# Attention scores from upper and lower halves: three single-pass rounds in four row groups in place of two fp32 passes

## The chip, the cores and the metric

The kernel runs on all 8 cores of one Trainium2 chip, each core with two of the 16 graphs and a copy of the weights; nothing is exchanged between cores. The metric is the device time in microseconds of the slowest core. Engines are named as in the profile: PE (matrix products; PEld its weight loads), DVE (vector), ACT (activations), POOL (GpSimd) and SP (it issues the DMAs).

## What is computed

Two attention layers over 512 nodes with 384 features, 12 heads of 32 features, each with a residual and a layer norm behind it.

```python
# layer 0
q, k, v = x @ Wq.T, x @ Wk.T, x @ Wv.T + bv            # split into 12 heads of 32
scores  = einsum('bqhd,bkhd->bhqk', q, k) * 384 ** -0.5 + 2 * adj
x = layernorm(x + (softmax(scores) @ v) @ Wo.T + bo)
# layer 1
q, k, v = x @ Wq + bq, x @ Wk + bk, x @ Wv + bv
scores  = q @ k / sqrt(32) + beta * adj, and -9e15 where adj is 0
x = layernorm(x + softmax(scores) @ v)
```

## The kernel before

A unit is one graph in one layer; a core does four of them: (0,0), (0,1), (1,0), (1,1). A unit has 12 waves, one for each group g of four heads (3 of them) and each chunk c of 128 queries (4 of them). A wave has four slots, one for each head, so a unit has 48 slots and the program 48 waves and 192 slots.

For each slot the engines do this. PE multiplies q of the head's 128 queries (32 rows by 128 columns, the weights) with k of the head (32 rows by 512 columns) into one of four PSUM banks `ps_s[:, h]`: L695. The four heads of a wave lie in the four groups of 32 rows of PE. DVE adds the bias, negates and takes the row's minimum (`maxima`, L883), ACT takes the exponential with its row sum (L799). PE turns the result in four 128x128 transposes (`turn`, L703); ACT or DVE copies it out (L808, L914, which slot is whose stands in the table `ON_DVE`). Once in eight slots PE multiplies the turned probabilities with v (`weigh_values`, L719, 32 records).

Each engine runs its own program in order. In slot s PE scores the wave that is four slots ahead if s is a multiple of 4 (`score`), turns slot s, and then does its side jobs; DVE does `maxima` of slot s+4, its turned copy of slot s, and then its part of the jobs that PE ended in slot s-1; ACT does the jobs of slot s-1, the turned copy and the exponential of slot s+4. Head h of a wave has to wait until DVE has read the same bank for the wave before (`maxed`): there are four banks and one wave fills all of them. Where PE waits below for "the fourth head" it waits for DVE's maximum of the fourth head of the wave before.

The side jobs are the projections and the transposes of other stages, placed by hand in the table `SCHEDULES`. The ones of interest are "q" and "k": nine products of 512 columns (L608), upper and lower halves of the input and the weights, in a bank of `ps_work`. Three for each of four units, so 24 such jobs. ACT copies the result to `q_sb` or `k_sb` (L783 with the bias of layer 1, L785 without); DVE has no part in it. The score products read `q_sb` and `k_sb` as fp32, which PE does in two passes: the profile has 384 records of L695 for 192 products. A "half" is a value rounded to the single-pass format fp32r (upper), or what is left of it (lower).

Of the kernel before, what the change touches and what calls it, by code (L numbers as in the profile page):

```python
# [135 lines left out]
def two_layer_graph_attention(nc, x, x_turned, adj, wq0, wk0, wv0, bv0, wo0, bo0,  # L136
                              wq1, bq1, wk1, bk1, wv1, bv1, beta, out):
    with ExitStack() as ctx:
# [31 lines left out]
        q_sb = sb("q_sb", [G, N])  # L170
        k_sb = sb("k_sb", [G, N])
# [59 lines left out]
        job_hi = {kind: signal(f"{kind}_hi_out", *per_job[kind]) for kind in "x"}  # L231
# [60 lines left out]
        def last_jobs():  # L292

            return [("n", LAST, i) for i in range(C // 2, C)]

# [305 lines left out]
        def _(pe):  # L601
# [151 lines left out]
        def _(act):  # L753
# [6 lines left out]
            def job(kind, unit, i):  # L760
# [18 lines left out]
                before, to, col = unit.before(), *{"q": (q_sb, bq_col), "k": (k_sb, bk_col)}[kind]  # L779
                if scored.begun(before, GH * C * (i + 1)):  # L780
                    act.wait_ge(scored.sem, scored.at(before, GH * C * (i + 1)))
                if unit.layer:
                    done = act.activation(to[:, i, :], ps_job, ACT.Identity, bias=col[:, i:i + 1])  # L783
                else:
                    done = act.activation(to[:, i, :], ps_job, ACT.Copy)  # L785
                done.then_inc(job_out[kind].sem, 1)
# [72 lines left out]
        def _(dve):  # L859
# [61 lines left out]
            def job(kind, unit, i):  # L921

                if kind in "vqk":
                    return
                ps_job = seat(kind, unit, i)
                if kind == "x":
                    dve.wait_ge(job_hi[kind].sem, job_hi[kind].at(unit, i + 1))
                    dve.tensor_tensor(xT_lo[:, i, :], ps_job, xT_hi[:, i, :].bitcast(F32),
                                      ALU.subtract).then_inc(job_out[kind].sem, 1)
# [128 lines left out]
```

## Time and profile before

| | |
|---|---|
| median of 3 runs | 352.25 us (350.36 to 352.64) |
| the profiled execution | 352.45 us; span of its slowest core 350.7 us |
| spans of the 8 cores | 345.8 to 350.7 us, granted clock 0.968 to 0.988 |
| PE busy | 320.6 us (91%), 2424 products |
| PE weight loads busy | 217.4 us (62%) |
| ACT busy | 248.6 us (71%) |
| DVE busy | 214.9 us (61%) |
| POOL busy | 107.3 us (31%) |

A row of the profile names engine, line, operation, output and inputs, shape, and the number of instructions (x). PE's products are pipelined: a record lasts longer than the time until the next one may start, so that the distance between starts is what PE is held for. PE's busy share therefore says that something is in flight, not that no product waits.

### The profile page before, as it was taken

To read this page: it belongs to the slowest core of one execution; us is meant where nothing else is said; L and a number is where in the kernel's file an instruction comes from. 1 tells how busy PE (TensorE), PEld (TensorE's weight loads), DVE (VectorE), ACT (ScalarE), POOL (GpSimd) and SP (SyncE) were. 2 spreads that over 40 slices of the span, in tenths; PEclk is the share of its full clock that TensorE was granted. 3 is DMA by queue.
4 is the path that set the end of the run, shared out by engine and by line. 5 is a ranking of instruction groups with operands and counts; after the bars stand their busy time and mean duration, and the time that the engine had idled before them with its cause. 6 is when DMAs were issued, how large, how long until landed. Compare 5 with 4: busy or idle time off the path is not lost.

```text
span 350.7 us, 6952 instructions; the slowest of 8 cores (345.8 to 350.7 us)
## 1 busy us (share of the span) xinstructions
PE 320.6 (91%) x2424; PEld 217.4 (62%) x2424; DVE 214.9 (61%) x596; ACT 248.6 (71%) x604; POOL 107.3 (31%) x84
## 2 busy tenths in 40 slices
PE   1789999999998999969999899999999999999980
PEld 0438776667675758537786575854776656656550
DVE  2242546837447458797345856597345977676775
ACT  4246679986977894766786768588667797887760
POOL 0480059511213765184015224011302532100021
PEclk9999999999999999998999999999999999999996
DMA  6970007001020012010010200000001000010002
GB/s 176 225 207 28 3 1 240 3 0 62 3 68 0 8 62 69 2 62 2 0 62 0 64 0 2 0 2 1 2 1 62 2 0 3 1 63 28 2 3 90
DMA packets 10226, 14.08 MB, mean 40 GB/s; under 512 B 1488, under 2 KB 7376, under 8 KB 10192
## 3 DMA queue, kind: packets, MB, share of 16 engines
q1 hardware_dynamic: 10192, 13.64, 12.8%
q8 instruction: 20, 0.33, 0.4%
q14 instruction: 14, 0.11, 0.1%
HBM read 12.06 MB, written 1.57 MB: 39 GB/s over the span
## 4 chain that ended last, share of the span: by engine, by line
PE 78%; DVE 7%; issue 5%; ACT 3%; DMA 3%; POOL 2%; SPq 1%; POOLq 0%; DVEq 0%; ACTq 0%
PE ps_work L608 26%; PE ps_work L703 22%; PE ps_s L695 17%; PE ps_work L719 11%; DMA probsT<-in_L_gnn_Wv_dram 3%; DVE minus_s L883 2%; ACT minus_s L799 1%; DVE x_rows L967 1%; DVE probsT L914 1%; ACT probsT L808 1%; POOL v_sb L541 1%; PE ps_work L666 1%; POOL x_rows L518 1%; POOL scratch L530 1%; DVE live_row L901 0%
## 5 line engine op out<-in xcount | busy, mean ns | idle before, releaser
L883 DVE CUSTOM_DVE_ANT_0 minus_s<-ps_s,bias 128x512 f32<-128x512 f32 x192 | 125.5, 684 | 65.1 <-PE ps_s L695 48.4
L799 ACT ACTIVATE minus_s<-minus_s,minus_max 128x512 f32<-128x512 f32 x192 | 137.8, 720 | 12.1 <-DVE minus_max L883 11.9
L703 PEld LDWEIGHTS ps_work<-ident,minus_s 128*128 128x128 f32 x768 | 87.0, 142 | 53.0 <-issue 35.9
L808 ACT ACTIVATE probsT<-ps_work 128x512 f32<-128x512 f32 x137 | 81.7, 597 | 50.4 <-PE ps_work L703 50.0
L703 PE MATMUL ps_work<-ident,minus_s 128*128 128x128 f32 x768 | 110.5, 281 | 2.9 <-DVE probsT L914 1.3
L695 PE MATMUL ps_s<-k_sb,q_sb 32*128 32x512 f32 x384 | 75.6, 667 | 3.0 <-DVE minus_max L883 2.0
L914 DVE COPY probsT<-ps_work 128x512 f32<-128x512 f32 x55 | 37.8, 688 | 47.9 <-PE ps_work L703 47.9
L719 PE MATMUL ps_work<-probsT,v_sb 128*32 128x256 f32 x768 | 46.4, 382 | 0.8 <-issue 0.8
L695 PEld LDWEIGHTS ps_s<-k_sb,q_sb 32*128 32x128 f32 x384 | 23.9, 190 | 24.9 <-DVE minus_max L883 14.6
L799 ACT ACTIVATION_READ_ACCUMULATOR minus_s<-minus_s,minus_max 128x1 f32 x192 | 37.7, 196 | 0.0
L719 PEld LDWEIGHTS ps_work<-probsT,v_sb 128*32 128x32 f32 x768 | 22.7, 109 | 17.1 <-issue 4.7
L499 POOL TENSOR_SCALAR bias<-raw 128x512 f32<-128x512 f32 x8 | 15.4, 1923 | 54.9 <-DMA raw<-in_adj_dram 34.7
L541 POOL TENSOR_TENSOR v_sb<-scratch,bv_row 128x512 f32<-128x512 f32 x12 | 15.4, 1301 | 51.7 <-ACT scratch L774 28.9
L608 PE MATMUL ps_work<-xT_hi,w_hi 128*128 128x512 f32 x69 | 22.3, 432 | 1.8 <-ACT q_sb L785 1.7
L608 PE MATMUL ps_work<-xT_lo,w_hi 128*128 128x512 f32 x69 | 23.2, 419 | 0.0
L608 PE MATMUL ps_work<-xT_hi,w_lo 128*128 128x512 f32 x69 | 20.4, 405 | 0.0
L518 POOL TENSOR_TENSOR x_rows<-scratch,x_rows 128x384 f32<-128x384 f32 x6 | 6.0, 1003 | 43.9 <-DVE scratch L937 43.8
L497 POOL TENSOR_TENSOR bias<-raw 128x512 f32<-128x512 f32 x8 | 8.2, 1039 | 35.0 <-DVE minus_max L883 24.8
L883 DVE DVE_READ_ACCUMULATOR2_ANT minus_max<- 128x1 f32 x192 | 15.8, 82 | 0.0
L608 PE MATMUL ps_work<-w_lo,xT_hi 128*128 128x384 f32 x48 | 15.4, 376 | 0.0
L608 PEld LDWEIGHTS ps_work<-xT_hi,w_lo 128*128 128x128 f32 x69 | 13.4, 195 | 2.8
L608 PEld LDWEIGHTS ps_work<-xT_lo,w_hi 128*128 128x128 f32 x69 | 13.4, 195 | 2.7
(81 smaller groups left out, 292.2 us busy)
## 6 DMA issues: line engine op xcount, KB each, us to landing
raw<-in_adj_dram SPq DMA_DIRECT2D x8, 512.0 KB, 3.6
x_rows<-in_x_dram SPq DMA_DIRECT2D x2, 768.0 KB, 10.0
out_dram<-x_rows SPq DMA_DIRECT2D x8, 192.0 KB, 1.9
probsT<-in_x_turned_dram SPq DMA_DIRECT2D x3, 256.0 KB, 5.6
scratch<-in_x_turned_dram SPq DMA_DIRECT2D x1, 768.0 KB, 4.6
probsT<-in_L_gnn_Wv_dram SPq DMA_DIRECT2D x1, 576.0 KB, 9.5
x_rows<-in_L_gnn_Wo_dram SPq DMA_DIRECT2D x1, 576.0 KB, 8.0
raw<-in_L_gnn_Wv_dram SPq DMA_DIRECT2D x1, 576.0 KB, 4.6
```

The source lines that it names most:

```text
L497: pool.tensor_tensor(to, raw_rows, raw_rows, ALU.add).then_inc(bias_out.sem, 1)
L499: pool.tensor_scalar(to, raw_rows, 0.0, MASKED, ALU.is_le, ALU.mult).then_inc(bias_masked.sem, 1)
L518: pool.tensor_tensor(rows[:, c, :], out_rows[:, c, :], rows[:, c, :], ALU.add)\
L541: pool.tensor_tensor(v_sb[:, g], v_new[:, :, cols], bv_row[:, unit.layer, None, cols].to_broadcast([P, C, P]), ALU.add).then_inc(v_placed. ...
L608: mm = pe.matmul(ps, s(t), m(t), start=(k == 0), stop=(k == len(terms) - 1))
L695: pe.matmul(ps_s[:, h, :], q_sb[rows, g, P * c:P * c + P], k_sb[rows, g, :], start=True, stop=True, tile_position=(HD * h, 0)).then_inc(sc ...
L703: mm = pe.transpose(to[:, P * kc:P * kc + P], probs[:, t // GH % HELD, t % GH, P * kc:P * kc + P], ident[:])
L719: mm = pe.matmul(to[HD * h:HD * h + HD, HALF * half:HALF * half + HALF], v_sb[:, g, kc, HD * h:HD * h + HD], probsT[:, b % 2, h, kc, :], s ...
L799: act.activation(probs[:, t // GH % HELD, h, :], minus_s[:, t // GH % HELD, h, :], ACT.Exp, bias=minus_max[:, b % RING, c, h:h + 1], scale ...
L808: act.activation(probsT[:, b % 2, h, :, P * c:P * c + P], seat("t", unit, t).rearrange("p (c q) -> p c q", c=C), ACT.Copy).then_inc(turned ...
L883: dve.tensor_tensor_reduce(minus_s[:, t // GH % HELD, h, :], ps_s[:, h, :], bias[:, 2 * half + c, :], -1.0, BIG, ALU.add, ALU.min, minus_m ...
L914: dve.tensor_copy(probsT[:, b % 2, h, :, P * c:P * c + P], seat("t", unit, t).rearrange("p (c q) -> p c q", c=C)).then_inc(turned_out_dve. ...
```

## The change

The copies of q and k are split into two halves as the other operands are: ACT writes the upper one, DVE subtracts it from the PSUM value and writes the lower one. Both lie in a new tile `qk` with two slots that groups take in turn (before, each of the three groups had its own place). `score` goes through the wave three times: upper times upper in all four heads, lower q times upper k, upper q times lower k, all summed in the same four banks. `scored` is raised in the third round. The two waits of a wave (q and k are there; the banks are free) stand ahead of the first round; since k's and q's `job_out` is now raised by DVE, the score waits for DVE's lower half, and so does the next user of the job's bank.

```diff
-        q_sb = sb("q_sb", [G, N])
-        k_sb = sb("k_sb", [G, N])
+        qk = sb("qk", [2, 4, N], F32R)
...
-                for h in range(GH):
-                    t, rows = GH * wave + h, slice(HD * h, HD * h + HD)
-                    if maxed.begun(unit, t - GH + 1):
-                        pe.wait_ge(maxed.sem, maxed.at(unit, t - GH + 1))
-                    pe.matmul(ps_s[:, h, :], q_sb[rows, g, P * c:P * c + P], k_sb[rows, g, :], start=True,
-                              stop=True, tile_position=(HD * h, 0)).then_inc(scored.sem, 1)
+                parts = qk_parts(unit, g)
+                for term, (i, j) in enumerate(((0, 0), (1, 0), (0, 1))):
+                    for h in range(GH):
+                        t, rows = GH * wave + h, slice(HD * h, HD * h + HD)
+                        if term == 0 and maxed.begun(unit, t - GH + 1):
+                            pe.wait_ge(maxed.sem, maxed.at(unit, t - GH + 1))
+                        mm = pe.matmul(ps_s[:, h, :], parts["q"][i][rows, P * c:P * c + P], parts["k"][j][rows],
+                                       start=(term == 0), stop=(term == 2), tile_position=(HD * h, 0))
+                        if term == 2:
+                            mm.then_inc(scored.sem, 1)
...
# ACT, the jobs "q" and "k"
-                if scored.begun(before, GH * C * (i + 1)):
-                    act.wait_ge(scored.sem, scored.at(before, GH * C * (i + 1)))
+                covered_unit, covered = two_groups_before(unit, i)
+                if scored.begun(covered_unit, GH * C * (covered + 1)):
+                    act.wait_ge(scored.sem, scored.at(covered_unit, GH * C * (covered + 1)))
+                hi = qk_parts(unit, i)[kind][0]
...
-                done.then_inc(job_out[kind].sem, 1)
+                done.then_inc(job_hi[kind].sem, 1)
...
# DVE, the jobs "q" and "k"
-                if kind in "vqk":
+                if kind == "v":
                     return
...
                     dve.wait_ge(job_hi[kind].sem, job_hi[kind].at(unit, i + 1))
...
+                    if kind in "qk" and unit.layer:
+                        col = (bq_col if kind == "q" else bk_col)[:, i:i + 1]
+                        done = dve.scalar_tensor_tensor(lo, ps_job, col, hi.bitcast(F32), ALU.add, ALU.subtract)
+                    else:
+                        done = dve.tensor_tensor(lo, ps_job, hi.bitcast(F32), ALU.subtract)
+                    done.then_inc(job_out[kind].sem, 1)
```

How the program of two engines reads before and after, at one place each. First PE, around the score of unit (0,0) in its slot 20. Before:

```order
L703 MATMUL ps_work<-ident,minus_s 128x128 x3
L695 MATMUL ps_s<-k_sb,q_sb 128x512 [waits maxed] x4
L703 MATMUL ps_work<-ident,minus_s 128x128 [waits expd,k_out]
```

After the change:

```order
L715 MATMUL ps_work<-ident,minus_s 128x128 x3
L705 MATMUL ps_s<-qk 128x512 [waits maxed] x4
L705 MATMUL ps_s<-qk 128x512 x8
L715 MATMUL ps_work<-ident,minus_s 128x128 [waits expd,k_out]
```

Four fp32 products with a wait on `maxed` each have become four with such a wait and eight without one behind them; the transposes behind it still wait for `k_out`, which DVE now raises.

Second DVE, in slots 16 to 20 of unit (0,0), around the job "k" of group 2, whose products PE ends in slot 16. Before:

```order
L883 ISA minus_s,minus_max<-ps_s,bias 128x512 [waits scored]
L883 ISA minus_max 128x1
L883 ISA minus_s,minus_max<-ps_s,bias 128x512 [waits scored]
L883 ISA minus_max 128x1
L883 ISA minus_s,minus_max<-ps_s,bias 128x512 [waits scored]
L883 ISA minus_max 128x1
L899 RECIPROCAL rinv<-sums 128x2x4 [waits expd]
```

After the change:

```order
L897 ISA minus_s,minus_max<-ps_s,bias 128x512 [waits scored]
L897 ISA minus_max 128x1
L947 TENSOR_TENSOR qk<-ps_work,qk 128x512 [waits k_hi_out]
L897 ISA minus_s,minus_max<-ps_s,bias 128x512 [waits scored]
L897 ISA minus_max 128x1
L897 ISA minus_s,minus_max<-ps_s,bias 128x512 [waits scored]
L897 ISA minus_max 128x1
L913 RECIPROCAL rinv<-sums 128x2x4 [waits expd]
```

DVE's stream has one more instruction, which waits for ACT's upper half, with two of the wave's maxima behind it.

## Rows read from the trace of the kernel before

**Rows 1.** The page's part 4: shares of the chain that ended last, by line.
```profile
PE ps_work L608 26%; PE ps_work L703 22%; PE ps_s L695 17%; PE ps_work L719 11%; DMA probsT<-in_L_gnn_Wv_dram 3%; DVE minus_s L883 2%; ACT minus_s L799 1%; DVE x_rows L967 1%; DVE probsT L914 1%; ACT probsT L808 1%; POOL v_sb L541 1%; PE ps_work L666 1%; POOL x_rows L518 1%; POOL scratch L530 1%; DVE live_row L901 0%
```

**Rows 2.** Timeline of PE from 183: start us, us, engine, line, operation, count.
```profile
183.32 0.87 PE L608 MATMUL ps_work<-xT_hi,w_lo 128*128 128x512 f32 x3
...
185.19 0.66 PE L703 MATMUL ps_work<-ident,minus_s 128*128 128x128 f32 x4
```

**Rows 3.** The same wave in narrower windows: first passes, second passes, weight loads.
```profile
184.12 0.71 PE L695 MATMUL ps_s<-k_sb,q_sb 32*128 32x512 f32 x4
...
184.65 0.61 PE L695 MATMUL ps_s<-k_sb,q_sb 32*128 32x512 f32 x4
...
184.12 0.31 PEld L695 LDWEIGHTS ps_s<-k_sb,q_sb 32*128 32x128 f32 x8 [0.37 <-issue]
```

**Rows 4.** Timeline of PE: twelve transposes back to back, and a single product.
```profile
58.07 1.47 PE L703 MATMUL ps_work<-ident,minus_s 128*128 128x128 f32 x12
...
242.83 0.27 PE L703 MATMUL ps_work<-ident,minus_s 128*128 128x128 f32 x1
...
183.79 0.40 PE L608 MATMUL ps_work<-xT_hi,w_lo 128*128 128x512 f32 x1
```

**Rows 5.** Line L928 of DVE: durations min/median/max in ns.
```profile
L928 DVE TENSOR_TENSOR xT_lo<-ps_work,xT_hi x6: 676/691/693, 155.9 to 243.2; 128x512 fp32r<-128x512 f32 x6
```

**Rows 6.** The chain in order of time: the program's first scores.
```profile
19.09 0.61 ACT k_sb L785
19.83 2.18 PE ps_s L695 x8
```

**Rows 7.** Timeline at 58: ACT's copy of k, DVE's maxima, PE's score.
```profile
58.59 0.59 ACT L785 ACTIVATE k_sb<-ps_work 128x512 f32<-128x512 f32 x1
...
58.72 0.69 DVE L883 CUSTOM_DVE_ANT_0 minus_s<-ps_s,bias 128x512 f32<-128x512 f32 x1
...
59.47 1.14 PE L695 MATMUL ps_s<-k_sb,q_sb 32*128 32x512 f32 x8
```

**Rows 8.** Timelines at the seven other such places, one or two rows each.
```profile
53.08 0.60 ACT L785 ACTIVATE q_sb<-ps_work 128x512 f32<-128x512 f32 x1 [2.16 <-PE ps_work L608]
...
55.57 0.31 PEld L695 LDWEIGHTS ps_s<-k_sb,q_sb 32*128 32x128 f32 x8 [0.37 <-DVE minus_max L883]
...
93.73 0.61 ACT L785 ACTIVATE k_sb<-ps_work 128x512 f32<-128x512 f32 x1
...
190.86 0.69 ACT L783 ACTIVATE k_sb<-ps_work,bk_col 128x512 f32<-128x512 f32 x1 [0.20 <-PE ps_work L608]
...
209.88 0.68 DVE L883 CUSTOM_DVE_ANT_0 minus_s<-ps_s,bias 128x512 f32<-128x512 f32 x1
...
251.25 0.68 ACT L783 ACTIVATE k_sb<-ps_work,bk_col 128x512 f32<-128x512 f32 x1
...
276.02 0.68 ACT L783 ACTIVATE k_sb<-ps_work,bk_col 128x512 f32<-128x512 f32 x1
...
303.26 0.69 ACT L783 ACTIVATE k_sb<-ps_work,bk_col 128x512 f32<-128x512 f32 x1 [0.47 <-PE ps_work L608]
```

**Rows 9.** Waits of line L695, PE and its loads: us, times.
```profile
  DVE minus_max L883: 16.6, 28
```

**Rows 10.** Timeline at 243: PE's score in two pieces, DVE's maxima beside it.
```profile
243.03 1.13 PE L695 MATMUL ps_s<-k_sb,q_sb 32*128 32x512 f32 x6
244.53 1.12 PE L695 MATMUL ps_s<-k_sb,q_sb 32*128 32x512 f32 x2 [0.36 <-DVE minus_max L883]
...
243.78 0.68 DVE L883 CUSTOM_DVE_ANT_0 minus_s<-ps_s,bias 128x512 f32<-128x512 f32 x1
```

**Rows 11.** Timeline at 310: the fourth head's load, DVE's next maximum, the next score's wait.
```profile
310.42 0.29 PEld L695 LDWEIGHTS ps_s<-k_sb,q_sb 32*128 32x128 f32 x2 [0.79 <-DVE minus_max L883]
310.64 0.69 DVE L883 CUSTOM_DVE_ANT_0 minus_s<-ps_s,bias 128x512 f32<-128x512 f32 x1 [0.27 <-PE ps_s L695]
...
314.99 0.29 PEld L695 LDWEIGHTS ps_s<-k_sb,q_sb 32*128 32x128 f32 x2 [1.31 <-DVE minus_max L883]
```

More of the change, by code:

```diff
@@ L230, in two_layer_graph_attention @@
         job_ready = {kind: signal(f"{kind}_ready", *counts) for kind, counts in per_job.items()}
-        job_hi = {kind: signal(f"{kind}_hi_out", *per_job[kind]) for kind in "x"}
+        job_hi = {kind: signal(f"{kind}_hi_out", *per_job[kind]) for kind in "xqk"}
         job_out = {kind: signal(f"{kind}_out", *per_job[kind]) for kind in "qkvnr"}
@@ L294, in last_jobs, with qk_parts, two_groups_before @@
             return [("n", LAST, i) for i in range(C // 2, C)]
+        def qk_parts(unit, g):
+            halves = qk[:, (G * (B * unit.layer + unit.graph) + g) % 2]
+            return {"q": (halves[:, 0], halves[:, 1]), "k": (halves[:, 2], halves[:, 3])}
+        def two_groups_before(unit, g):
+            return (unit, g - 2) if g >= 2 else (unit.before(), G + g - 2)
         def weighed_at(slot, own, post):
@@ L778, in job @@
                     return
-                before, to, col = unit.before(), *{"q": (q_sb, bq_col), "k": (k_sb, bk_col)}[kind]
-                if scored.begun(before, GH * C * (i + 1)):
-                    act.wait_ge(scored.sem, scored.at(before, GH * C * (i + 1)))
+                covered_unit, covered = two_groups_before(unit, i)
+                if scored.begun(covered_unit, GH * C * (covered + 1)):
+                    act.wait_ge(scored.sem, scored.at(covered_unit, GH * C * (covered + 1)))
+                hi = qk_parts(unit, i)[kind][0]
                 if unit.layer:
-                    done = act.activation(to[:, i, :], ps_job, ACT.Identity, bias=col[:, i:i + 1])
-                else:
-                    done = act.activation(to[:, i, :], ps_job, ACT.Copy)
-                done.then_inc(job_out[kind].sem, 1)
+                    col = (bq_col if kind == "q" else bk_col)[:, i:i + 1]
+                    done = act.activation(hi, ps_job, ACT.Identity, bias=col)
+                else:
+                    done = act.activation(hi, ps_job, ACT.Copy)
+                done.then_inc(job_hi[kind].sem, 1)
             def att_hi_part(unit, own, g):
@@ L921, in job @@
             def job(kind, unit, i):
-                if kind in "vqk":
+                if kind == "v":
                     return
                 ps_job = seat(kind, unit, i)
-                if kind == "x":
+                if kind in job_hi:
                     dve.wait_ge(job_hi[kind].sem, job_hi[kind].at(unit, i + 1))
-                    dve.tensor_tensor(xT_lo[:, i, :], ps_job, xT_hi[:, i, :].bitcast(F32),
-                                      ALU.subtract).then_inc(job_out[kind].sem, 1)
+                    hi, lo = (xT_hi[:, i, :], xT_lo[:, i, :]) if kind == "x" else qk_parts(unit, i)[kind]
+                    if kind in "qk" and unit.layer:
+                        col = (bq_col if kind == "q" else bk_col)[:, i:i + 1]
+                        done = dve.scalar_tensor_tensor(lo, ps_job, col, hi.bitcast(F32), ALU.add, ALU.subtract)
+                    else:
+                        done = dve.tensor_tensor(lo, ps_job, hi.bitcast(F32), ALU.subtract)
+                    done.then_inc(job_out[kind].sem, 1)
                     return
```

## The prediction

> **What bounds the kernel now.** I read the chain that ended last first. Four lines of PE carry three quarters of it, the score products (L695) 17% [rows 1], about 60 us of the span. So PE's program order sets the end, and what a wave of scores holds PE for counts nearly at full price. Next I read the timeline of PE for one wave that nothing disturbs, in wide and in narrow windows [rows 2, 3]. The first passes of all four heads start at 184.12, the second ones at 184.65, the next transposes at 185.19: a wave holds PE for 1.07 us. The four row groups already work side by side, so the change can't win that a second time; it can only shorten the passes. Last I read the waits of L695: PE waited for DVE's maxima 28 times, 16.6 us in all [rows 9]. Those are the places where PE comes back for a bank that DVE hasn't read yet. DVE is busy for 61% of the span only, but it runs ahead of PE by up to four maxima and PE depends on that lead.
>
> **The price of a pass.** Twelve transposes of 128 columns take 1.47 us and one record lasts 0.27 [rows 4], so one starts every (1.47 - 0.27) / 11 = 0.109 us; 512 columns in an fp32 pass are then 4 x 0.109 = 0.436, at most. In the wave 0.53 and 0.54 us lie between the starts [rows 2, 3], which leaves 0.10 for the first weight load, that nothing covers, and 0.11 for the turn to the next kind of product. A single-pass product of 512 columns: three take 0.87 us and one record is 0.40 [rows 2, 4], so one starts every 0.235. That row has 128 rows of weights for each product; no row has fp32r in row groups. Bounds: 0.218, half an fp32 pass, from below, and 0.235 from above if four of them run side by side as the fp32 passes do. I take 0.23, near the row that is the same format and width.
>
> The new wave: 0.10 load, 3 x 0.23 = 0.69, 0.11 turn, 0.90 us in place of 1.07. That is 0.17 us for each of 48 waves, **8.2 us less**; with 0.218 a wave is 0.865 and it is 9.8. For the weight loads of rounds two and three to be free they must run under the products of the same row group. In the wave all eight loads end 0.31 us after the start [rows 3], when the first passes have 0.2 us to go, so the second pass's loads did so. The Trainium skill, "TensorE: Matmul & The Clock Gate", section on packing small matmuls, has it that weight loads overlap with products in flight only when the row group differs. By that rule each round would pay its own load; this trace does not agree, its second load lies inside the first pass.
>
> Where PE waits for the fourth head, the tail behind the wait shrinks too: before 0.53 + 0.43 + 0.11 = 1.07 us from 244.53 on [rows 10], now 0.90. So the saving holds in those waves as well.
>
> **What DVE takes on.** There are 24 subtractions of 128x512 from PSUM. The nearest row is L928, 0.69 us [rows 5]; the 12 in layer 1 add a bias on the way, which I price the same. 24 x 0.69 = 16.6 us takes DVE from 214.9 to 231.5 us, 66%: not a bound by its sum. But each also waits for ACT's upper half, in DVE's order, and what stands behind it are the maxima for which PE waits.
>
> First scores: PE starts them at 19.83, just after ACT's copy of k that started at 19.09 [rows 6]. Now a subtraction and a handover of 0.06 lie between: **0.75 us more**, with no cover. q's own one is covered by k's products.
>
> The clearest of the others is at 58 [rows 7]. ACT can copy k only at 58.59 (PE has just ended its products) and is done at 59.18. DVE by then had run on to the fourth head's maximum, started at 58.72, and PE scored without a wait at 59.47. Now two maxima stand behind the subtraction: 59.24 + 0.69 + 0.61 + 0.61 is 61.15, and the fourth head waits 1.7 us. At 53 the same with one maximum, one turned copy and one maximum behind it: 53.68 + 0.06 + 0.61 for the subtraction's step (back to back, DVE's operations follow each other at 0.61) + 1.22 + 0.69 = 56.3, against PE's score at 55.57: 0.7. At 209.88 the subtraction lands right ahead of the fourth head's maximum, which PE already waits for: 0.7. At the places of 93.73, 190.86, 251.25, 276.02 and 303.26 the copy of ACT likewise ends within a microsecond of the time when PE wants the banks or DVE's unbroken queue leads up to it [rows 8]; each between 0.3 and 1.0, I take 0.7. Together 1.7 + 7 x 0.7 = **6.6 us more**. At the other 14 places DVE sits idle behind it for longer than 0.69, and I count nothing; without that cover they would cost up to 14 x 0.69 = 9.7.
>
> **What the rounds change in order.** At 243.03 six of the eight records of a wave start, and the last two at 244.53 [rows 10]: heads one to three ran both passes while the fourth waited. DVE had three finished scores in stock the moment it was done. In rounds, the second and third stand behind the fourth head's wait, so nothing is finished until it is over. At 310.42 the fourth head was released and DVE went on at 310.64; the next wave's fourth head was released at 314.99, with DVE hardly idle between [rows 11]. Now DVE starts 0.10 + 2 x 0.23 + 0.40 (the last record) + 0.18 of handover after the release, at 311.6: 0.9 later at the most, 0.7 if the first head goes ahead. Four waves hand such a gap on to the next wait (near 145, 232, 310 and 321); elsewhere DVE waits for a transpose of PE before it needs the time. 4 x 0.6 = **2.4 us more**.
>
> ACT's copies keep their size and place. With two slots for q and k instead of three, a copy waits for the scores of two groups earlier; in the schedule these end at least as early as its own products, except in slot 40 of unit (1,0), where it may stand for part of a microsecond, once. Below nothing: none of the new waits can bring a gain.
>
> **The sum**, against the profiled execution (352.45, span 350.7, and 0.2 above the median of the runs): 352.45 - 8.2 + 0.75 + 6.6 + 2.4 = 354.0. For the median 353.8.
>
> **The rivals.**
> *DVE's lateness is taken in.* PE stands for some 16.6 us on DVE alone in 28 waits [rows 9]; a new stall ahead of an old one gives the others time and the old one shrinks. If half of the 9.0 us goes that way and the round is 0.218: 352.45 - 9.8 + 0.75 + 4.5 = 347.9, faster by 1.2%. Against it: the old waits mostly begin with a transpose of PE itself, which moves along. It decides from about 5 us of delay downwards. Chance 0.20.
> *DVE's lead is thinner than I count.* The subtraction delays also at half of the 14 places that I left at nothing: + 4.8, 358.8, slower. For it: while DVE stands for ACT's copy, its turned copies stand too, and PE waits for their banks. Against: in most of those places the records of DVE show several idle microseconds. Chance 0.24. "TensorEngine Tiling (Array Packing)" of the Trainium skill, section on the PSUM bottleneck, says the like in general: tiling speeds up the products, not the reading of their PSUM results.
> *Each round pays its weight load* (the rule above): 3 x (0.10 + 0.23) + 0.11 = 1.10 us a wave, 0.03 more than before. 352.45 + 1.4 + 9.75 = 363.6. The loads of [rows 3] speak against it. Chance 0.05.
> *The row groups don't run side by side in fp32r*, so that the change doesn't do what it says: 12 x 0.23 + 0.21 = 2.97 us a wave, + 91 us, 443. The fp32 passes do run so [rows 3]; nothing shows that the format matters. Chance 0.02.
>
> **How the numbers follow.** The sum has 0.47, its own range 351 to 357, from a round of 0.218 to 0.235 and 0.3 to 1.0 us at each of the seven places. The remaining 0.02 is for what I don't see. The range goes to 347 and 360: it leaves out the last two rivals and the far ends of the first two. A measurement of this kernel can tell about 1% from no change, 348.7 to 355.8. Faster holds most of the first rival: 0.18. Slower holds the second, the third and fourth, and the upper end of the sum: 0.35. Within 1%: 0.47.
>
> **What would show it.** L695's successor has 576 records, in rounds of four that start about 0.23 us apart, and 0.90 us from a wave's start to the next transposes; 1.10 would be the weight loads, over 2 the row groups. Its share of the chain falls to some 14%. DVE has 24 more operations near 0.69 us, the one at 58 starting only after ACT's copy, and PE's wait for DVE's maxima rises from 16.6 us by 8 to 10. In stalled waves DVE idles for close to a microsecond after the release, and no record of rounds two or three starts ahead of it. I am wrong if those waits hardly grow, if a round lies outside 0.218 to 0.235, or if PE waits for q, k or their banks (`q_out`, `k_out`) in many places.

## The result and the profile after

The changed kernel takes 360.38 us (359.75 to 361.95, 4 runs), the kernel before beside it 351.71 (350.36 to 352.64, 4 runs): ratio 1.026, interval 1.021 to 1.031, so slower by 2.6%. The prediction said 353.8, 347 to 360, most likely no change. The time is outside its range, and the sign was missed. All ratios in this document leave out disturbed executions, among them two of e10's four (above 390 us, one die at a granted clock of 0.80 to 0.87) and one of e11's six (350.91 us).

The head of the page after (compare DVE's predicted 231.5 us, and the new low places in the row of PE's granted clock):

```profile
span 358.0 us, 7362 instructions; the slowest of 8 cores (355.6 to 358.0 us)
PE 313.1 (87%) x2616; PEld 225.4 (63%) x2616; DVE 232.4 (65%) x620; ACT 249.7 (70%) x604; POOL 108.6 (30%) x84
PEclk9997999999999999899999999999999899998997
```

The wave that [rows 2, 3] show, in the changed kernel: PE's timeline, one row for the wave whole and one for the next transposes, then the same wave in narrow windows, where the rows hold the records of one round, of two, and of rounds two and three, and last the weight loads of the whole wave.

```profile
185.32 0.97 PE L705 MATMUL ps_s<-qk 32*128 32x512 f32 x12
186.22 0.66 PE L715 MATMUL ps_work<-ident,minus_s 128*128 128x128 f32 x4
...
185.32 0.51 PE L705 MATMUL ps_s<-qk 32*128 32x512 f32 x4
...
185.32 0.74 PE L705 MATMUL ps_s<-qk 32*128 32x512 f32 x8
...
185.66 0.63 PE L705 MATMUL ps_s<-qk 32*128 32x512 f32 x8
...
185.31 0.53 PEld L705 LDWEIGHTS ps_s<-qk 32*128 32x128 f32 x12 [0.37 <-issue]
```

From 185.32 to 186.22 are 0.90 us, in place of 1.07. With each further round the group ends 0.23 us later (0.51, 0.74, 0.97). So the part that the change is about does what was predicted, to the hundredth. Then PE's waits at the scores, the row that answers to [rows 9], and the forms of DVE's new subtractions:

```profile
  DVE minus_max L897: 34.4, 53
```
```profile
L947 DVE TENSOR_TENSOR qk<-ps_work,qk x12: 676/691/692, 16.6 to 126.9; 128x512 fp32r<-128x512 f32 x12
L945 DVE SCALAR_TENSOR_TENSOR qk<-ps_work,bq_col,qk x6: 743/750/752, 166.5 to 303.6; 128x512 fp32r<-128x512 f32 x6
L945 DVE SCALAR_TENSOR_TENSOR qk<-ps_work,bk_col,qk x6: 745/750/751, 169.8 to 308.4; 128x512 fp32r<-128x512 f32 x6
```

The waits for maxima grew from 16.6 us in 28 to 34.4 in 53, by 17.8 where 8 to 10 were forecast. The subtraction with a bias takes 0.75 us, not 0.69.

**Where in the program the time goes.** The table below (worked out from the traces, not a view of one) has in its second column the start of a slot's transposes in the kernel before, in us, median of the eight cores, and in the others how much later it starts in each kernel. Four slots are a wave, slot 20 is the place at 58. It serves all experiments but e7. A step is the rise from one wave to the next; the table has only some of the 48 waves, and steps between waves that it leaves out come from the same data.

```
slot  before  after     e1     e2     e3     e4     e5     e6     c1     e8     e9    e10    e11
   0   24.94   1.87  -0.55   2.69   1.82  -2.64   3.21   2.49  -3.10  -2.46   0.20  -0.20  -2.25
  12   46.11   1.25  -1.00   2.51   1.19  -2.74   2.77   2.11  -2.19  -2.45   0.10  -0.21  -2.14
  16   54.53   1.84  -1.03   3.19   1.79  -2.16   3.72   2.71  -1.80  -1.86   0.10   2.58  -1.82
  20   58.43   3.37  -1.21   4.88   3.32  -0.63   3.55   4.23  -1.80  -0.33   2.31   4.32  -1.97
  44   94.36   3.01  -2.06   5.19   3.01  -0.98   4.83   3.87  -1.80  -0.64   2.31   4.65  -1.43
  96  190.24   1.20  -3.93   4.92   0.80  -3.00   3.51   2.04  -2.11  -2.42   2.71   5.76  -2.99
 100  194.56   1.61  -4.10   5.34   1.22  -2.59   4.21   2.46  -2.11  -2.01   3.05   6.13  -3.15
 108  209.51   1.95  -4.42   5.99   1.55  -2.04   5.26   2.79  -2.11  -1.68   3.64   6.73  -3.48
 120  231.49   1.63  -4.73   6.00   1.23  -2.36   4.95   2.48  -2.11  -2.00   3.64   6.72  -3.80
 124  235.55   2.31  -4.05   6.00   1.24  -1.69   5.62   3.15  -2.11  -1.98   3.65   6.72  -3.79
 132  251.47   2.76  -4.38   6.78   1.69  -1.22   6.25   3.60  -2.11  -1.53   3.65   7.45  -4.11
 140  267.81   2.65  -4.71   6.86   1.64  -1.33   7.01   3.49  -2.09  -1.57   3.66   7.47  -4.40
 148  278.75   4.31  -4.52   8.26   3.00   0.43   7.59   4.98  -2.09  -0.43   5.01   8.91  -4.53
 152  284.15   5.62  -4.68   9.21   3.61   1.20   7.42   4.81  -2.09   0.79   5.01   9.84  -4.68
 160  297.82   5.30  -5.01   9.21   3.27   0.89   7.10   4.49  -2.09   0.45   5.01   9.83  -5.02
 164  303.20   6.16  -5.17  10.24   4.14   1.75   6.94   5.35  -2.08   1.31   5.61  10.80  -5.18
 172  313.82   6.84  -4.25  10.24   3.81   2.50   7.50   5.90  -2.08   0.99   5.61  10.80  -5.51
 176  319.88   8.14  -4.11  10.24   3.65   4.11   8.14   5.74  -2.08   0.82   5.61  10.80  -5.67
 180  324.10   8.03  -4.23  10.24   3.48   4.00   8.03   5.63  -2.08   0.66   5.61  10.80  -5.84
 184  329.08   7.86  -4.39  10.24   3.33   3.83   7.87   5.46  -2.08   0.51   5.61  10.80  -5.99
```

In the changed kernel the first scores start 2.47 us later (slot 0 already has two waves' saving in it). In its column nearly every wave gives back 0.17, and steps stand against it. Three places show what they are. First the one at 58, [rows 7], all engines' timeline:

```profile
59.98 0.59 ACT L799 ACTIVATE qk<-ps_work 128x512 fp32r<-128x512 f32 x1
...
60.60 0.69 DVE L947 TENSOR_TENSOR qk<-ps_work,qk 128x512 fp32r<-128x512 f32 x1 [1.05 <-ACT qk L799]
60.85 0.18 PEld L705 LDWEIGHTS ps_s<-qk 32*128 32x128 f32 x2 [0.17 <-issue]
...
61.21 0.68 DVE L897 CUSTOM_DVE_ANT_0 minus_s<-ps_s,bias 128x512 f32<-128x512 f32 x1
...
61.82 0.69 DVE L897 CUSTOM_DVE_ANT_0 minus_s<-ps_s,bias 128x512 f32<-128x512 f32 x1
...
62.57 0.53 PEld L705 LDWEIGHTS ps_s<-qk 32*128 32x128 f32 x9 [0.43 <-DVE minus_max L897]
```

DVE stood 1.05 us for ACT's copy, then the subtraction and the two maxima behind it, and the fourth head's load came 1.72 us after the wave's start. The predicted 1.7.

Second, the start of the program, on core 1. Before, k's first product followed ACT's copy of q:

```profile
14.84 1.65 PE L608 MATMUL ps_work<-xT_hi,w_hi 128*128 128x512 f32 x3 [1.72 <-ACT q_sb L785]
```

Now, all engines:

```profile
14.06 0.58 ACT L799 ACTIVATE qk<-ps_work 128x512 fp32r<-128x512 f32 x1
14.18 1.36 DVE L881 SCALAR_TENSOR_TENSOR w_lo<-probsT,w_hi 128x1152 fp32r<-128x1152 f32 x1 [3.30 <-ACT w_hi L770]
...
15.46 0.68 DVE L947 TENSOR_TENSOR qk<-ps_work,qk 128x512 fp32r<-128x512 f32 x1
16.20 0.71 PEld L616 LDWEIGHTS ps_work<-xT_hi,w_hi 128*128 128x128 f32 x3 [3.35 <-DVE qk L947]
...
20.77 0.69 DVE L947 TENSOR_TENSOR qk<-ps_work,qk 128x512 fp32r<-128x512 f32 x1 [4.63 <-ACT qk L799]
...
21.61 0.98 PE L705 MATMUL ps_s<-qk 32*128 32x512 f32 x12 [1.50 <-DVE qk L947]
```

k's product is written to the bank that q's product holds, so PE waits for the last reader of that bank. That was ACT; it is now DVE, whose subtraction stands behind a weight's lower half and ends at 16.14. q's subtraction isn't covered by k's products: it is ahead of them.

Third, a stretch late in the program. PE's timeline on core 1, the same 32 products (L731) twice:

```profile
309.54 1.93 PE L731 MATMUL ps_work<-probsT,v_sb 128*32 128x256 f32 x32
...
317.65 0.49 PE L705 MATMUL ps_s<-qk 32*128 32x512 f32 x1 [0.40 <-DVE minus_max L897]
319.25 0.96 PE L705 MATMUL ps_s<-qk 32*128 32x512 f32 x9 [1.11 <-DVE minus_max L897]
...
321.12 3.16 PE L731 MATMUL ps_work<-probsT,v_sb 128*32 128x256 f32 x32
```

And the busy time of the engines on that core in two windows of 14 us (start:end, us, then PE, PEld, DVE, ACT and POOL with their counts, granted clock, share of the DMA engines, GB/s):

```profile
276.00:290.00 14.00, 13.51 (x113) 8.18 (x112) 8.88 (x24) 11.08 (x29) 2.84 (x3) 0.88 0.00 0
318.00:332.00 14.00, 11.97 (x100) 7.19 (x100) 9.55 (x28) 9.90 (x27) 0.00 (x0) 0.88 0.11 40
```

A granted clock of 0.88 over 14 us is 14 x 0.12 x 2 = 3.4 us at the lower level (1.2 GHz); the other windows between 262 and 332 read 1.00. It is there in all eight cores, from about 283 and from about 320, each time after PE had stood for DVE's maxima (0.40 and 1.11 us in the rows above, ahead of the second). The kernel before has 1.00 in both windows.

### The profile page after: what moved, and what is told of

It is laid out like the page before. It is cut to its first block and busy times, and to the rows that moved or that the text cites. A ratio compares the mean times of both kernels' runs of the same rounds, so it can differ in the third digit from the quotient of the medians.

```text
span 358.0 us, 7362 instructions; the slowest of 8 cores (355.6 to 358.0 us)
## 1 busy us (share of the span) xinstructions
PE 313.1 (87%) x2616; PEld 225.4 (63%) x2616; DVE 232.4 (65%) x620; ACT 249.7 (70%) x604; POOL 108.6 (30%) x84
## 3 DMA queue, kind: packets, MB, share of 16 engines
HBM read 12.06 MB, written 1.57 MB: 38 GB/s over the span
## 5 line engine op out<-in xcount | busy, mean ns | idle before, releaser
L715 PE MATMUL ps_work<-ident,minus_s 128*128 128x128 f32 x768 | 112.6, 283 | 4.1 <-DVE probsT L928 1.5
L705 PE MATMUL ps_s<-qk 32*128 32x512 f32 x576 | 63.4, 441 | 13.8 <-DVE minus_max L897 11.1
L928 DVE COPY probsT<-ps_work 128x512 f32<-128x512 f32 x55 | 37.8, 688 | 34.9 <-PE ps_work L715 34.8
L705 PEld LDWEIGHTS ps_s<-qk 32*128 32x128 f32 x576 | 30.7, 185 | 35.8 <-DVE minus_max L897 23.3
L731 PE MATMUL ps_work<-probsT,v_sb 128*32 128x256 f32 x768 | 49.3, 400 | 0.8 <-issue 0.8
L731 PEld LDWEIGHTS ps_work<-probsT,v_sb 128*32 128x32 f32 x768 | 23.5, 114 | 19.2 <-issue 7.8
L947 DVE TENSOR_TENSOR qk<-ps_work,qk 128x512 fp32r<-128x512 f32 x12 | 8.2, 687 | 12.9 <-ACT qk L799 12.8
L616 PEld LDWEIGHTS ps_work<-xT_hi,w_hi 128*128 128x128 f32 x69 | 11.8, 195 | 6.9 <-DVE qk L947 4.8
```

Source lines behind the costliest of these rows:

```text
L616: mm = pe.matmul(ps, s(t), m(t), start=(k == 0), stop=(k == len(terms) - 1))
L705: mm = pe.matmul(ps_s[:, h, :], parts["q"][i][rows, P * c:P * c + P], parts["k"][j][rows], start=(term == 0), stop=(term == 2), tile_posit ...
L715: mm = pe.transpose(to[:, P * kc:P * kc + P], probs[:, t // GH % HELD, t % GH, P * kc:P * kc + P], ident[:])
L731: mm = pe.matmul(to[HD * h:HD * h + HD, HALF * half:HALF * half + HALF], v_sb[:, g, kc, HD * h:HD * h + HD], probsT[:, b % 2, h, kc, :], s ...
L928: dve.tensor_copy(probsT[:, b % 2, h, :, P * c:P * c + P], seat("t", unit, t).rearrange("p (c q) -> p c q", c=C)).then_inc(turned_out_dve. ...
```

## The experiments

The first four take the change apart.

**e1_rounds_only**: the three rounds without DVE's part. ACT alone reports q and k; the lower halves are zero from the start, so that the two lower terms of the scores are left out in value, not in time.

```diff
-                done.then_inc(job_hi[kind].sem, 1)
+                done.then_inc(job_out[kind].sem, 1)
...
-                if kind == "v":
+                if kind in "vqk":
                     return
```

> The changed kernel with its three rounds, but DVE does no subtraction of q or k: ACT's copy alone says that they are there, and the lower halves are zeros that POOL writes once at the start (so the output lacks the two lower terms). Theory A (the subtractions in DVE's queue cost the time): 351.7 - 8.2 + up to 2.4 for the rounds' order, 343.5 to 346. Theory B (the rounds themselves cost it, by their order behind the fourth head's wait and the clock that falls in such waits): 352 or more, with stretches at half the clock near 282 and 320 us.

Measured: 347.77 us against 351.46, ratio 0.990 (0.986 to 0.993). In the table the 0.17 arrives at wave after wave, down to -5.3 at slot 168. The 347.77 is above the 343.5 to 346 of the theory that the subtractions cost it all. One late step at slot 124 and one at slot 172 remain: they belong to the rounds, not to the subtractions. The second includes a half-clock stretch in five of the cores. Between slots 140 and 152 three waves give nothing back (-4.71 to -4.68, where they owed 0.5).

**e2_subtractions_only**: the other half. The scores stay as before, in fp32, and DVE makes all 24 lower halves, into a tile that nobody reads, with the same waits for its banks and in front of the scores.

```diff
+                if kind in "qk":
+                    dve.wait_ge(job_hi[kind].sem, job_hi[kind].at(unit, i + 1))
+                    hi = (q_sb if kind == "q" else k_sb)[:, i, :]
...
+                        done = dve.tensor_tensor(lower[:, n], ps_job, hi, ALU.subtract)
+                    done.then_inc(job_out[kind].sem, 1)
```

> The kernel before with its two fp32 passes; DVE makes all 24 subtractions after ACT's copy, into a tile that nobody reads, and only then says that q or k is there. Theory A: 351.7 + 2.3 at the start + about 7 at the eight places, 360 to 362, and perhaps stretches at half the clock on top. Theory B: under 355, since the fp32 heads don't wait for each other.

Measured: 362.49, ratio 1.030 (1.026 to 1.035). The column of e2 is flat but for the start (2.5) and steps at slots 16, 20, 44, 100, 108, 132, 144 to 152 and 164: the eight places that the prediction names, and no other upward step of more than 0.2. None of the 14 places left at nothing shows a step above that.

Apart, the two halves end at -4.2 and +10.2 (slot 180), 6.0 together. In one kernel it is 8.0. What only the two together have is a half-clock stretch at both late places in all cores; e2 has the one near 287 in four of them.

**e3_head_by_head**: the same twelve products, but each head's three in a row, so that the fourth head's wait no longer stands ahead of rounds two and three.

```diff
-                for term, (i, j) in enumerate(((0, 0), (1, 0), (0, 1))):
-                    for h in range(GH):
+                for h in range(GH):
+                    for term, (i, j) in enumerate(((0, 0), (1, 0), (0, 1))):
```

> The changed kernel with the three products of a head one behind the other, then the next head's, in place of rounds over the heads. If PE lets the row groups run side by side in this order too, as the fp32 passes did: a wave keeps its 0.90 us, heads one to three are finished while the fourth waits, and the time is 360.4 - 2.4 (theory A), or 354 to 355 if the stretches at half the clock go with the gap (theory B). If the row groups then run one after another: over 420.

Measured: 355.78, ratio 1.012 (1.009 to 1.016), 4.6 us under the changed kernel. PE's timeline of the undisturbed wave on core 1, and the wait for maxima:

```profile
184.91 0.99 PE L705 MATMUL ps_s<-qk 32*128 32x512 f32 x12
185.83 0.66 PE L715 MATMUL ps_work<-ident,minus_s 128*128 128x128 f32 x4
```
```profile
  DVE minus_max L897: 15.1, 29
```

A wave is 0.92 us: products of one head in a row cost nothing, the row groups run side by side in this order too. The waits go back from 53 to 29. The steps at slots 124 and 172 are gone (0.01 and -0.16 there), and the stretch at 320 is in no core, the one at 280 in four of eight. What the rounds' order does is told by the changed kernel at the two places (core 1; the fourth head's release on PE, then DVE's next maximum):

```profile
313.96 0.96 PE L705 MATMUL ps_s<-qk 32*128 32x512 f32 x9 [0.60 <-DVE minus_max L897]
...
314.90 0.69 DVE L897 CUSTOM_DVE_ANT_0 minus_s<-ps_s,bias 128x512 f32<-128x512 f32 x1 [0.99 <-PE ps_s L705]
...
320.18 0.69 DVE L897 CUSTOM_DVE_ANT_0 minus_s<-ps_s,bias 128x512 f32<-128x512 f32 x1 [0.48 <-PE ps_s L705]
```

314.90 - 313.96 is 0.94 us, and 320.18 - 319.25 is 0.93. Before, at the same sort of place, it was 0.22 [rows 11].

**e4_first_bank**: only the planner's time for the first jobs is changed, so that q's and k's first products get banks of their own.

```diff
-                    take(*step, n - 100)
+                    take(*step, n + 0.5)
```

> The changed kernel with one number changed, which gives the first k product a bank of its own instead of the bank of the first q product. If k's products wait at the start for DVE's lower half of q, as the row at 16.2 us reads, they start 1.35 us sooner: 358.5 to 359. If the start is set by something else (the weights' landing, the clock): 360.4.

Measured: 356.33, ratio 1.013 (1.010 to 1.017). All of it stands at the start, -2.64 in place of 1.87 at slot 0. Core 1, PE's k products right behind q's, and the first scores:

```profile
13.45 1.49 PE L616 MATMUL ps_work<-xT_hi,w_hi 128*128 128x512 f32 x3
...
17.27 0.69 DVE L947 TENSOR_TENSOR qk<-ps_work,qk 128x512 fp32r<-128x512 f32 x1 [1.51 <-ACT qk L799]
...
18.11 0.97 PE L705 MATMUL ps_s<-qk 32*128 32x512 f32 x12 [1.50 <-DVE qk L947]
```

From 21.61 to 18.11. The bank is what holds the start up. But the gain, 4.0 us in the runs' medians, is well above the 1.35 us sooner that was expected, and the kernel before also had k's product wait for a bank, so part of it is a gain of its own.

The next ones ask for the size of that part, and for what the clock costs.

**c1_before_first_bank**: e4's edit in the kernel before, as a control.

> The kernel before with the one number of e4 changed: the first k product gets its own bank. ACT's copy of q frees that bank in this kernel, so k's products would start 2 us sooner but still end after the weights are there: 349 to 350. It is what e4 and the version below have to be compared with.

Measured: 348.79 against 352.15, ratio 0.991 (0.987 to 0.994). So the bank is worth 3.1 us at slot 0 and 1.8 at slot 20 in the kernel before, 4.5 and 4.0 in the changed one; 1.4 to 2.2 lie between them. What the change added can also be read without the bank: k's first product starts at 14.53 before and at 16.10 after (medians of the eight cores), 1.57 us later, and with the 0.75 of k's own subtraction that is 2.3 of the 2.5.

The rest of what the bank gives is in the products themselves. PE's k products in c1, core 1:

```profile
12.80 0.98 PE L608 MATMUL ps_work<-xT_hi,w_hi 128*128 128x512 f32 x3
13.62 0.86 PE L608 MATMUL ps_work<-xT_lo,w_hi 128*128 128x512 f32 x3
```

The first three take 0.98 us and the next three 0.86, right behind q's, where the same core needed 1.65 and 1.48 in the kernel before and 1.44 and 1.49 in the changed one. The granted clock in that stretch reads 1.00 in c1, 0.56 in the changed kernel, and 1.00 in the kernel before in spite of its slow products, so these profiles don't settle whether it is the clock.

**e6_fill_two_waits**: in the last unit, the first three heads of two waves run two more products each ahead of their own first one, into a bank that their own then overwrites. PE works where it stood.

```diff
+                        if unit.layer and unit.graph and wave in (2, 8) and term == 0 and h < GH - 1:
+                            for again in range(2):
+                                pe.matmul(ps_s[:, h, :], parts["q"][i][rows, P * c:P * c + P], parts["k"][j][rows],
+                                          start=True, stop=True, tile_position=(HD * h, 0))
```

> The changed kernel in which PE repeats the first product of heads one to three twice in the two waves that wait longest before its clock falls (those that start near 281 and 318 us); the repeats are overwritten. DVE's work and its waits stay. Theory (the two stretches of 3.4 us at half the clock come from PE's standing in these waves and cost 1.6 us each): no such stretches, 357.2. Rival (the clock falls for another reason, or it costs nothing beside the waits): 360.4.

Measured: 358.36, ratio 1.017 (1.012 to 1.023). PE's timeline at one of the two places (L707 are the added products), and the two windows of core 1 again:

```profile
281.13 0.72 PE L707 MATMUL ps_s<-qk 32*128 32x512 f32 x2
281.70 0.39 PE L709 MATMUL ps_s<-qk 32*128 32x512 f32 x1
```
```profile
276.00:290.00 14.00, 13.83 (x127) 9.79 (x126) 10.51 (x31) 12.54 (x32) 4.12 (x4) 1.00 0.00 0
318.00:332.00 14.00, 12.44 (x134) 7.74 (x133) 11.15 (x32) 10.74 (x28) 0.00 (x0) 1.00 0.09 33
```

Twelve products more, and the clock is 1.00 in both windows; none of the eight cores has either stretch. From slot 140 to slot 180 the changed kernel loses 5.38 us (8.03 - 2.65), this one 2.14 (5.63 - 3.49). The difference is 3.2 us, 1.6 for each stretch. e3 says the same without an edit: from the wave ahead of its stretch at 280 to the next, its cores with it take 8.69 us and those without it 7.06. The median of the runs improves by only 2.0 us (360.38 to 358.36), and the intervals of the two ratios, 1.021 to 1.031 and 1.012 to 1.023, overlap, so the price of a stretch rests on the traces. In its profile this kernel's start was 0.6 to 0.9 us later, and a stretch near 147 stands in all eight cores, where the changed kernel has it in four; nothing here gives a cause for either.

**e5_late_subtraction**: DVE's subtractions are gathered and issued behind the fourth head's maximum of the wave, to keep them out of the maxima's way (and the planner's times are set to that).

```diff
+                            if todo[0] in "qk":
+                                lowers.append(todo)
+                            else:
+                                job(*todo)
+                    if slot % GH == GH - 1:
+                        while lowers:
+                            job(*lowers.pop(0))
```

> The changed kernel with DVE's subtraction of q and k moved behind the fourth head's maximum of its wave (the next slot that is 3 modulo 4), and the banks planned for that. Theory A (what stands in DVE's queue behind the subtraction costs the time, not the subtraction): the steps at the waves that start near 57, 66, 216, 264 and 313 us, 0.7 to 1.7 us each, go; 355 to 357. Rival (DVE's longer work as such): 359 or more.

Measured: 360.35, ratio 1.023 (1.019 to 1.028): nothing. The steps at slots 20, 44, 108 and 164 go, among them the dearest one, and those from 144 to 152 shrink from 3.0 us to 0.4; those at 16 and 132 grow (to 0.95 and 0.8). Others come, of 0.7 at slot 24, 0.5 and 0.8 at 32 and 36, 0.7 and 1.4 at 100 and 104, and 0.9 at 140. The 1.4 is a half-clock stretch near 199 in seven cores, while the one near 283 is left in one core. The profile's start is also 1.3 us later than the changed kernel's, with no cause seen. Why the other steps come wasn't taken apart: a late lower half holds its bank longer, but in this trace PE stands for a lower half only at the start.

**e7_all_three**: e3, e4 and e5 together.

> The changed kernel with head by head order, the first bank and the late subtraction together. If their gains add (4.6, 4.1 and 4 us from 360.4): 347 to 349, under both kernels and near the before kernel with its first bank. If they overlap: 351 to 353.

Measured: 351.99, ratio 1.000 (0.998 to 1.002). That is the time of before.

The next two ask what it is in the subtractions that delays: DVE's time, or its wait for ACT.

**e9_work_no_wait**: the kernel before with 24 subtractions of constants from SBUF at the same places in DVE's order. They wait for nothing and hold no bank.

```diff
+                if kind in "qk":
+                    n = 2 * (G * (B * unit.layer + unit.graph) + i) + "qk".index(kind)
+                    same = ident[:, None, :].to_broadcast([P, C, P])
+                    dve.tensor_tensor(lower[:, n].rearrange("p (c n) -> p c n", c=C), same, same, ALU.subtract)
+                    return
```

> The kernel before with 24 subtractions of 128x512 added to DVE at the places of the change's own, on a constant in SBUF, written to a tile that nobody reads; they wait for nothing and nobody waits for them. If the waits cost the time: 352 to 354 (351.7 + at most 2). If the 16.6 us of work as such do: 358 or more.

**e10_work_and_wait**: the same, with the wait for ACT's copy ahead of each.

```diff
+                    dve.wait_ge(job_out[kind].sem, job_out[kind].at(unit, i + 1))
```

> The same as the run with work alone, but each of the 24 subtractions first waits in DVE's queue for ACT's copy of that q or k; the banks and the scores still wait for ACT alone. If DVE's standing there with maxima behind it is the cause of the steps: 362.5 of the version with subtractions only, less its 2.3 at the start, 359 to 361, with the step of 1.7 us at the wave near 62. If the steps came from q's and k's banks or scores being freed late by DVE: 352 to 354.

Measured: 356.76 for e9, ratio 1.016 (1.013 to 1.018), and 362.7 for e10, ratio 1.033 (1.031 to 1.035). The durations of e9's new line, and two of the long ones beside POOL's work:

```profile
L930 DVE TENSOR_TENSOR lower<-ident x24: 681/686/2306, 14.8 to 307.2; 128x512 fp32r<-128x512 f32 x24
```
```profile
54.26 3.47 POOL L511 TENSOR_TENSOR x_rows<-x_rows,bo_row 128x1536 f32<-128x1536 f32 x1
55.98 2.31 DVE L930 TENSOR_TENSOR lower<-ident 128x512 fp32r<-128x512 f32 x1
...
278.51 1.28 POOL L542 TENSOR_TENSOR v_sb<-scratch,bv_row 128x512 f32<-128x512 f32 x1
...
278.77 1.57 DVE L930 TENSOR_TENSOR lower<-ident 128x512 fp32r<-128x512 f32 x1
```

The work alone costs 5.6 us by slot 184, work and wait 10.8. But their operation is not quite the change's. It reads SBUF, and in seven of 24 cases on this core it lasts 0.8 to 2.3 us, each time beside a POOL operation, so that e9 adds 22.1 us to DVE where e2 adds 17.2. e2's, which reads PSUM, never takes more than 0.75. The step of 2.2 at slot 20 in e9 holds one such slow operation, the steps at 144 and 148 another (1.57 us), and e10's step of 2.8 at slot 16 one of 2.79 us.

What is left untouched by them still says that both count. At slots 16, 44 and 132 e9 has no step where e2 has 0.7, 0.3 and 0.8: there it is the wait. At slots 100, 108 and 164 it has 0.3, 0.6 and 0.6 of e2's 0.4, 0.7 and 1.0 without a wait: there it is mostly DVE's time. For slot 20 and for 144 to 152 these two runs can't tell.

**e8_order_and_bank**: e3 and e4 without e5.

> The changed kernel head by head and with the first bank, without the late subtraction. Additive: 360.4 - 4.6 - 4.1 = 351.7, the same as with the late subtraction (which then gives nothing). If the late subtraction helped there: 354 or more.

Measured: 352.23 against 351.07, ratio 1.003 (1.001 to 1.005). With e7 at 1.000 the late subtraction gives a third of a per cent at most. The fair comparison is with c1, which has the bank but not the change: 1.003 / 0.991 = 1.012. Head by head and with the bank mended, the change still costs 1.2%; what is left of its steps stands at the places of the subtractions, with a half-clock stretch near 280 in four of the eight cores.

**e11_split_on_pool**: e8 with DVE's work given to POOL. ACT copies q and k whole, POOL makes upper and lower halves from SBUF, except for the first four jobs, which have no time for it. A PSUM bank is free again once ACT has read it.

```diff
+                    hi, lo = qk_parts(unit, i)[kind]
+                    pool.tensor_tensor(hi, whole[kind][:, i], factor_col[:, ONE, None].to_broadcast([P, N]), ALU.mult)\
+                        .then_inc(pool_hi.sem, 1)
...
+                    pool.tensor_tensor(lo, whole[kind][:, i], hi.bitcast(F32), ALU.subtract)\
+                        .then_inc(job_out[kind].sem, 1)
```

> The changed kernel head by head and with the first bank; ACT writes q and k whole into SBUF as before, and POOL makes both halves from there (1.04 and 1.29 us each), for all but the first four jobs, at points of its program where it was idle and the scores are four or more slots away. If DVE's share in the lower halves is what took the gain: every wave keeps its 0.15 to 0.17 us and nothing else moves, 344 to 346, under both kernels and under the 348.8 of the kernel before with the first bank. If POOL's halves or its bias behind them come too late, or its work slows DVE: 350 or more, with PE waiting for POOL.

Measured: 348.24 against 352.19, ratio 0.985 (0.982 to 0.989), the best of all.

```profile
PE 314.1 (91%) x2616; PEld 233.2 (67%) x2616; DVE 222.5 (64%) x600; ACT 248.3 (72%) x604; POOL 154.7 (45%) x124
```

POOL takes 46 us more (154.7 against 108.6), and beyond small steps that c1 has too the column has one upward step, 1.2 us at slot 28. The column falls by 0.15 a wave to -6.0 at slot 184, where c1 has -2.1. The times are closer than that, and 348.24 is above the 344 to 346 expected. The table is a median of cores and the time is the slowest core's: the eight spans have a median of 342.6 us here and 346.4 in c1, the slowest 346.7 and 347.6. The two slowest of this version have a half-clock stretch near 311. The ratios are 0.985 here and 0.991 for c1, their intervals overlap, and the quotient of e11's two medians is 0.989, so that this version is faster than c1 is likely and not shown.

## Why the prediction was wrong

Two steps of the working failed most. It left TensorE's clock out of the sum, which cost 3.2 us, and it took q's subtraction at the start as covered, which with k's own makes 2.5 us in place of 0.75. The forecast's mechanism for the subtractions and for the rounds' order held, with sizes somewhat off.

The terms of the sum, each beside what the column of after shows. A step is counted with the 0.17 us that its wave should have given back; both sides end near slot 184.

```
term of the prediction          predicted   measured
saving of the waves                 -8.2       -7.1   (47 x 0.17 = 8.0; about 0.9 doesn't arrive)
first scores                        +0.75      +2.5
eight places of subtractions        +6.6       +7.9
rounds' order                       +2.4       +1.8
TensorE's clock                      none      +3.2
sum                                 +1.6       +8.3   (slot 184: 7.9; the runs' medians: 8.7)
```

**The wave: right.** 0.90 us as forecast, rounds 0.23 apart. All twelve loads have ended at 185.84, when the products of round two, begun at 185.66, are still running, so each load lies under products, though the next round's load goes to the row group that is at work. The rule of the Trainium skill ("TensorE: Matmul & The Clock Gate", section on packing small matmuls) that loads overlap only across row groups is not what this kernel does, in rounds or, in e3, with three loads of one row group in a row. Its rival would have been 1.10 us a wave. The saving is almost whole; about 0.9 us are missing in single waves. e1 misses them too at slots 76, 80 and 116, so there they aren't the subtractions'; their cause stays open.

**The first scores: a failed step**, "q's own one is covered by k's products". It took k's products for work beside the subtraction, and they stand behind it, through the bank. The trace of before had the sign of it: k's first product began just after ACT's copy of q, the bank's last reader then. +2.5 in place of 0.75; e1 (-0.55 at slot 0) and e2 (+2.69) put it on the subtractions, e4 on the bank. By slot 4 about 0.4 of the 2.5 are gone again (waves 0 to 2 gain 0.95 us there in place of 0.51), which is the distance of the measured sum, 8.3, from the 7.9 of slot 184.

**The eight places: right in place, short in one size.** Net steps are 1.7 at 58, as predicted; 0.8 at 53; 0.5, 0.6, 0.7 and 0.8 at 93.73, 190.86, 209.88 and 251.25, each priced at 0.7. 303.26 has 1.0, and 276.02 has 1.9 in two or three waves (3.5 from slot 140 to 152 less one clock stretch of 1.6), where 0.7 was said. e2 has the same places without the rounds. That the operation takes 0.75 us in layer 1, not 0.69, explains 0.06 of each of the five places there, from 190.86 on. What makes 276.02 so dear stays open. e1, without any subtraction, misses 0.5 us at the same waves, so part is the rounds'; e2's four cores without a clock stretch lose 0.9 to 1.8 there, so most is the subtractions'.

**The rounds' order: right in kind, too many places.** Four waves at 0.6 were forecast; two show it, near 235 and near 314 in before's time, with 0.9 each (0.7 was named as one bound and 0.9 as the other). e3 takes away these two steps and no other.

**The clock: left out of the sum**, and the largest single miss, 3.2 of the 6.7 us between the two sums. The working priced every wait by its own length. In the last unit the granted clock falls to 1.2 GHz at two places, for 3.4 us each, after PE has stood for DVE's maxima, and what PE does then takes up to 1.64 times as long (3.16 against 1.93 for the same 32 products). e6 shows that the standing is the cause: with products in these waits neither stretch comes. Neither the waits of the subtractions (e2: a stretch near 287 in four of eight cores, none at 320) nor those of the rounds (e1: one at 308 in five) do it everywhere; together they do.

**The rivals.** The second, "DVE's lead is thinner", had a time close to the result, 358.8, and its mechanism is not what happened: it let the subtractions delay at half of the 14 covered places, and they do at none. That its number was near is luck. The first, lateness taken in by older waits, is refuted by e2: +10.2 in full view. The sentence of the Trainium skill beside the second ("TensorEngine Tiling (Array Packing)", section on the PSUM bottleneck), that tiling speeds up products and not the reading of their results, agrees with this case in part: PE's rounds won 7 us, and DVE's 24 further reads of PSUM cost more than that, at the eight places and at the start. The rounds' order and the clock cost the rest.

**Range and chances.** The bounds of each term were added as if only prices were uncertain. The upper bound of 360 had no term for something absent from the sum, and slower had 0.35. Its own lower end was also added up wrong: with a round of 0.218 and seven places at 0.3 the sum gives 354.0 - 1.6 - 2.8 = 349.6, not 351. The 443 of the fourth rival leaves out the 9.75 that the third counts.

## What to carry to other kernels

When an operation moves a PSUM bank's last read from one engine to another, look up the next writer of that bank in the planner's order, and what stands ahead of the new reader in its own queue: that is the price, not the operation's length. A new wait of TensorE can cost more than its length: here the clock fell behind two of them, and each time that was 1.6 us more. So look at the granted clock of the stretches behind the waits, and try products in the wait. Where several products of one accumulation wait on one late head, write them head by head: the products cost the same, and finished results are in stock when the wait is over.

## What the hardware showed

The same clock stretch, 3.4 us at 1.2 GHz and 1.6 us of time, began in all eight cores within 3 us of each other in the program, and twelve added products took it away at both places: 5.38 us lost from slot 140 to slot 180 became 2.14, by more work on the busiest engine. Stretches elsewhere stayed: e6 still has one near 147.

Three fp32r products of 32 rows and 512 columns in one row group, one behind another, with a weight load each, take hardly longer than in rounds (0.92 and 0.90 us for the twelve products of a wave).

A DVE subtraction of 128x512 in SBUF took up to 2.3 us (e9) and 2.8 us (e10) in place of 0.69 beside some POOL operations that read and write SBUF; in e9, on core 0, seven of ten that ran beside POOL were slowed, and none of the others. From PSUM the change's 24 subtractions took 0.75 us at most in all eight cores, beside POOL or not.
